# Triangle update in a pair-mixing block: the first operand's high rows turned channel by channel on 64 rows, and six operand buffers each loaded by one transfer over 128 rows

**Profiler page.** How to read it: one execution, slowest core, us unless ns; L and a number is a source line. 1 busy time by engine, 2 the same in 40 slices (tenths; PEclk the granted TensorE clock), 3 DMA queues, 4 the chain that set the end, 5 groups by cost and what they waited for, 6 DMA issues and landing times. The chain is left out here.

```text
span 1445.6 us, 32131 instructions
## 1 busy us (share of the span) xinstructions
PE 1351.6 (93%) x9880; PEld 1134.5 (78%) x9880; DVE 1221.8 (85%) x4099; ACT 981.9 (68%) x2295; POOL 1000.4 (69%) x1559
## 2 busy tenths in 40 slices
PE   6999999999999996898789999699999999999994
PEld 3887778877788876788666666499999999999984
DVE  7989898998898974776799999777888888888897
ACT  3888888888888883333366666345677677667773
POOL 4999999999999994444378888444555555555574
PEclk9999999999999998999999999799999999999998
DMA  9999999999999999999689996311222222322313
GB/s 219 222 257 257 257 248 253 247 253 257 240 257 258 254 254 255 288 280 274 186 261 292 297 291 207 107 45 44 88 70 78 84 78 74 88 74 74 88 45 88
DMA packets 358394, 270.63 MB, mean 187 GB/s; under 512 B 60720, under 2 KB 333074, under 8 KB 358226
## 3 DMA queue, kind: packets, MB, share of 16 engines
q1 hardware_dynamic: 356664, 267.90, 70.7%
q10 hardware_dynamic: 1290, 0.46, 0.2%
q0 software_dynamic: 272, 0.21, 0.1%
HBM read 174.17 MB, written 94.37 MB: 186 GB/s over the span
## 5 line engine op out<-in xcount | busy, mean ns | idle before, releaser
L1529 ACT ACTIVATE hT<-psH_d,b 128x512 f32<-128x512 f32 x288 | 197.8, 688 | 155.4 <-PE psH_d L1569 155.3
L658 PE MATMUL psZ_a<-w_all,xT_a 128*128 128x128 f32 x1728 | 230.0, 277 | 0.0
L658 PE MATMUL psZ_a<-w_all,xT_block 128*128 128x384 f32 x576 | 214.0, 495 | 5.4 <-DVE low_ab L727 5.4
L658 PEld LDWEIGHTS psZ_a<-w_all,xT_a 128*128 128x128 f32 x1728 | 209.8, 192 | 2.4 <-ACT xT_a L566 2.1
L582 ACT ACTIVATE sig_a<-psZ_a 128x256 f32<-128x256 f32 (+1 forms) x360 | 153.5, 426 | 79.6 <-PE psZ_a L658 49.0
L594 POOL TENSOR_SCALAR shared<-shared,coefs_early 128x128 f32<-128x128 f32 x468 | 203.4, 450 | 0.0
L645 PE MATMUL psT_a<-ident,shared 128*128 128x128 f32 x1152 | 186.3, 274 | 3.5 <-issue 2.0
L645 PEld LDWEIGHTS psT_a<-ident,shared 128*128 128x128 f32 x1152 | 141.1, 142 | 54.5 <-issue 26.7
L1223 DVE TENSOR_SCALAR shared<-shared,coef 128x128 f32<-128x128 f32 x288 | 179.1, 681 | 1.6 <-POOL xh_b L1603 1.6
L1596 POOL TENSOR_TENSOR u_d<-u_d,gamma 128x512 f32<-128x512 f32 x72 | 94.1, 1308 | 118.0 <-ACT u_d L1512 116.7
L1603 POOL TENSOR_TENSOR xh_b<-shared,b 128x512 f32<-128x512 f32 x72 | 93.4, 1297 | 105.5 <-DVE ffn_sum L1664 104.3
(11 more groups left out here) (231 smaller groups left out, 3161.7 us busy)
## 6 DMA issues: line engine op xcount, KB each, us to landing
shared<-in_x_dram SPq DMA_DIRECT2D x48, 512.0 KB, 5.6
scratch_xT<-xT_block SPq DMA_DIRECT2D x36, 512.0 KB, 5.3
shared<-scratch_xT SPq DMA_DIRECT2D x36, 512.0 KB, 5.1
scratch_x<-x_c SPq DMA_DIRECT2D x36, 512.0 KB, 3.9
shared<-scratch_x SPq DMA_DIRECT2D x36, 512.0 KB, 3.6
shared<-in_x_dram SPq DMA_DIRECT2D x48, 256.0 KB, 5.2
shared<-L_conv_protein_pair_dram SPq DMA_DIRECT2D x24, 512.0 KB, 7.0
shared<-in_L_conv_l_pair_dram SPq DMA_DIRECT2D x24, 512.0 KB, 8.6
```

The source lines that it names most:

```text
L658: ins = nc.tensor.matmul(out, turned_x(G, i, t0, size)[:, j * P:j * P + P], rhs[i], start=True, stop=True)
L1529: nc.scalar.activation(hT[:, S % 2, f, :], psH[:, f, :], ACT.Gelu, bias=s["b1"][:, f:f + 1]).then_inc(gelued, 1)
```

**Timings so far.**

- median of 3 runs: 1455.27 us (1450.34 to 1455.79)
- the profiled execution's own time: 1447.55 us
- its span in the trace: 1445.6 us
- PE busy: 1351.6 us (93%)
- DVE busy: 1221.8 us (85%)
- queue of nearly all DMA (q1): 267.90 MB, 70.7% of 16 engines' span
- triangle, first transpose to last sum: about 559 to 707 us
- mean granted clock of TensorE: 0.979

**Computes.**

```python
# N = 192, EC = 128 channels in, C = 64 channels of the triangle
zn = _ln(_ln_c(x), ln_g, ln_b); pp, lp, ip = (_ln(t, ln_g, ln_b) for t in (protein_pair, l_pair, inter_pair))
gate_proj = lambda x, Wg, bg, W, b: sigmoid(x @ Wg + bg) * (x @ W + b)
ab1, ab2, ab3 = (gate_proj(zn, Wg_k, bg_k, W_k, b_k) * zm for k in (1, 2, 3))
pp = gate_proj(pp, Wg2, bg2, W2, b2)
lp = gate_proj(lp, Wg1, bg1, W1, b1)
ip = gate_proj(ip, Wg1, bg1, W1, b1)
g = sigmoid(zn @ Wend + bend)
block = einsum('bikc,bkjc->bijc', pp, ab1) + einsum('bikc,bjkc->bijc', ab2, lp) + ab3 * ip
x = x + g * (_ln(block, lnc_g, lnc_b) @ Wsum + bsum) * zm
# then, on the 36,864 tokens of x: router over 8 experts, top 2 per batch row, GELU, layer norm, residual
```

**Patch.** The scratch tensors become two, one for low rows and one for high rows. In the high one, 64 rows of one operand lie above 64 rows of another (lp above ab1, pp above ab2), so that one transfer over 128 rows loads both. A group has six loads instead of nine. The second copy of ab1's high rows, shifted by one channel, which let one transpose turn two channels, is gone. Each channel's high rows are turned by a transpose of their own on rows 64 to 127. All six buffers of the first set now lie in the space of the first three inputs of the projection.

```diff
-OPERANDS = ("ab1_high", "ab1_low", "pp_low", "ab2_low", "lp_low", "mov_high", "sta_high")
+HIGH_OPERANDS = ("sta_high", "mov_high")
+HIGH_AT = {0: (64, 0), 1: (0, 1), 2: (0, 0)}
+OPERANDS = ("ab1_low", "ab2_low", "pp_low", "mov_high", "sta_high", "lp_low")
...
-    if name == "ab1_high":
-        return [(to(first, SPARE), view("s_ab", high, g)), (to(second, SPARE - 1), view("s_ab", high, g))]
-    if name == "mov_high":
-        return [(to(first), view("s_pp", high, g)), (to(second), view("s_ab", high, g + NCG))]
-    if name == "sta_high":
-        return [(to(second), view("s_lp", high, g))]
-    return [(to(), view({"ab1_low": "s_ab", "pp_low": "s_pp", "ab2_low": "s_ab", "lp_low": "s_lp"}[name], low,
-                        g + NCG * (name == "ab2_low")))]
-N_LOADS = 9
+    if name in HIGH_OPERANDS:
+        return bufs[name][:, lo:hi], d["s_high"][:, NCG * HIGH_OPERANDS.index(name) + g, lo:hi]
+    return bufs[name][:, lo:hi], d["s_low"][:, NCG * KINDS_B.index(name[:-4]) + g, lo:hi]
+N_LOADS = 6
...
-                sp.wait_ge(stored[0], 48 * NBLK)
-                load_operands(of_ab, *late)
-                sp.wait_ge(stored[1], 48 * NBLK)
-                load_operands(of_pp, *late)
-                sp.wait_ge(turned, NG_A * n + PASS_START[3] + STA_GROUPS)
-                load_operands(OPERANDS[6:], *early)
-                sp.wait_ge(stored[2], 48 * NBLK)
-                load_operands(of_lp + OPERANDS[6:], *late)
+                for i in range(3):
+                    sp.wait_ge(stored[i], 48 * NBLK)
+                    load_operands(OPERANDS[2 * i:2 * i + 2], *late)
...
-                wide, high = psT[:, Q % 2, 0, 0:2 * N], psT[:, Q % 2, 1, 0:2 * N]
-                ends = lambda ap: ap.rearrange("p (e j) -> p e j", e=2)[:, :, P:N]
-                for half, a in ((wide, 0), (high, P)):
+                halves = ((psT[:, Q % 2, 0, :], 0), (psT[:, Q % 2, 1, :], P))
+                for half, a in halves:
                     for e in range(2):
                         nc.tensor.transpose(half[:, N * e:N * e + P], row(par, "ab1_low", a, 2 * q + e), ident[:])
-                    ins = nc.tensor.transpose(ends(half), row(par, "ab1_high", a, 2 * q), ident[:])
+                for half, a in halves:
+                    for e in range(2):
+                        ins = nc.tensor.transpose(half[:, N * e + P:N * e + N], row(par, "sta_high", a, 2 * q + e)[64:P],
+                                                  ident[64:P, 64:P])
...
-                nc.vector.tensor_copy(sta_now[64:P, Q % 2], pair_of(sta_high, Q, slice(64, P))).then_inc(packed_dve, 1)
+                nc.vector.tensor_copy(sta_now[64:P, Q % 2], pair_of(sta_high, Q, slice(0, 64))).then_inc(packed_dve, 1)
...
-    d["s_ab"] = scratch("scratch_ab", (N, 2 * NCG, N * CC))
-    d["s_pp"] = scratch("scratch_pp", (N, NCG, N * CC))
-    d["s_lp"] = scratch("scratch_lp", (N, NCG, N * CC))
+    d["s_low"] = scratch("scratch_low", (P, len(KINDS_B) * NCG, N * CC))
+    d["s_high"] = scratch("scratch_high", (P, 2 * NCG, N * CC))
```

More of the change, by code:

```diff
@@ L359, in chain_step, with operand_load @@
     ins.then_inc(stepped, 1)
-OPERANDS = ("ab1_high", "ab1_low", "pp_low", "ab2_low", "lp_low", "mov_high", "sta_high")
+KINDS_B = ("ab1", "ab2", "pp", "lp")
+HIGH_OPERANDS = ("sta_high", "mov_high")
+HIGH_AT = {0: (64, 0), 1: (0, 1), 2: (0, 0)}
+OPERANDS = ("ab1_low", "ab2_low", "pp_low", "mov_high", "sta_high", "lp_low")
 OPERAND = N * CC
-SPARE = 16
-OPERAND_SIZES = [OPERAND + SPARE * (name == "ab1_high") for name in OPERANDS]
-OPERAND_AT = {name: sum(OPERAND_SIZES[:k]) + OPERAND_SIZES[k] - OPERAND for k, name in enumerate(OPERANDS)}
+OPERAND_AT = {name: k * OPERAND for k, name in enumerate(OPERANDS)}
 def operand_views(flat):
-    return {name: flat[:, sum(OPERAND_SIZES[:k]):sum(OPERAND_SIZES[:k + 1])] for k, name in enumerate(OPERANDS)}
-def operand_loads(bufs, d, name, g, a_lo, a_hi):
+    return {name: flat[:, at:at + OPERAND] for name, at in OPERAND_AT.items()}
+def operand_load(bufs, d, name, g, a_lo, a_hi):
     lo, hi = CC * a_lo, CC * a_hi
-    view = lambda name, rows, g: d[name][rows, bass.ds(g, 1), lo:hi].rearrange("b o c -> b (o c)")
-    to = lambda rows=slice(0, P), shift=0: bufs[name][rows, lo + shift:hi + shift]
-    low, high, first, second = slice(0, P), slice(P, N), slice(0, 64), slice(64, P)
-    if name == "ab1_high":
-        return [(to(first, SPARE), view("s_ab", high, g)), (to(second, SPARE - 1), view("s_ab", high, g))]
-    if name == "mov_high":
-        return [(to(first), view("s_pp", high, g)), (to(second), view("s_ab", high, g + NCG))]
-    if name == "sta_high":
-        return [(to(second), view("s_lp", high, g))]
-    return [(to(), view({"ab1_low": "s_ab", "pp_low": "s_pp", "ab2_low": "s_ab", "lp_low": "s_lp"}[name], low,
-                        g + NCG * (name == "ab2_low")))]
-N_LOADS = 9
-STA_GROUPS = -(-OPERAND // (PASSES[3][2] * CH))
+    if name in HIGH_OPERANDS:
+        return bufs[name][:, lo:hi], d["s_high"][:, NCG * HIGH_OPERANDS.index(name) + g, lo:hi]
+    return bufs[name][:, lo:hi], d["s_low"][:, NCG * KINDS_B.index(name[:-4]) + g, lo:hi]
+N_LOADS = 6
 def project_phase(nc, d, s):
@@ L401, in project_phase @@
         sem = lambda name: ctx.enter_context(nc.semaphore(name))
-        tiles_in = [s["shared"][:, SPARE + TPB * CH * i:SPARE + TPB * CH * (i + 1)].rearrange("p (t c) -> p t c", t=TPB)
+        tiles_in = [s["shared"][:, TPB * CH * i:TPB * CH * (i + 1)].rearrange("p (t c) -> p t c", t=TPB)
                     for i in range(len(PASSES))]
@@ L462, in load_operands @@
                 for name in names:
-                    for dst, src in operand_loads(s["operands"], d, name, 0, a_lo, a_hi):
-                        sp.dma_start(dst, src).then_inc(s["operands_loaded"][0], 16)
+                    sp.dma_start(*operand_load(s["operands"], d, name, 0, a_lo, a_hi)).then_inc(s["operands_loaded"][0], 16)
             def load_third(i, k, n):
@@ L472, in store_out @@
                     sp.wait_ge(multiplied, NG_A * n + PASS_END[i])
-                    dst, groups = (d["s_ab"], d["s_pp"], d["s_lp"])[i], (2 * NCG, NCG, NCG)[i]
-                    sp.dma_start(dst[0:P, :, bass.ds(CC * BLOCK_A * n, CC * BLOCK_A)],
+                    first, groups = NCG * KINDS_B.index(("ab1", "pp", "lp")[i]), (2 * NCG, NCG, NCG)[i]
+                    rows, k = HIGH_AT[i]
+                    high = d["s_high"][rows:rows + 64, NCG * k:NCG * k + groups]
+                    sp.dma_start(d["s_low"][:, first:first + groups, bass.ds(CC * BLOCK_A * n, CC * BLOCK_A)],
                                  low_out[i][:, 0:groups, :]).then_inc(stored[i], 16)
                     for h in range(2):
-                        sp.dma_start(dst[P:N, :, bass.ds(CC * BLOCK_A * n + CC * HALF_A * h, CC * HALF_A)],
+                        sp.dma_start(high[:, :, bass.ds(CC * BLOCK_A * n + CC * HALF_A * h, CC * HALF_A)],
                                      high_out[i][64 * h:64 * h + 64, 0:groups, :]).then_inc(stored[i], 16)
@@ L510, in last_body @@
                 early, late = (0, N - BLOCK_A), (N - BLOCK_A, N)
-                of_ab, of_pp, of_lp = (("ab1_high", "ab1_low", "ab2_low"), ("pp_low", "mov_high"), ("lp_low",))
                 for k in range(len(CHUNKS)):
@@ L780, in triangle_phase @@
         sem = lambda name: ctx.enter_context(nc.semaphore(name))
-        flats = [s["shared"], sb("operands_odd", [P, sum(OPERAND_SIZES)])]
+        flats = [s["shared"], sb("operands_odd", [P, len(OPERANDS) * OPERAND])]
         sets = [s["operands"], operand_views(flats[1])]
@@ L822, in _ @@
                 for name in OPERANDS:
-                    for dst, src in operand_loads(sets[g % 2], d, name, g, 0, N):
-                        sp.dma_start(dst, src).then_inc(loaded[g % 2], 16)
+                    sp.dma_start(*operand_load(sets[g % 2], d, name, g, 0, N)).then_inc(loaded[g % 2], 16)
             for packed in (turned, packed_act, packed_pool, packed_dve):
@@ L1751, in metaformer_kernel @@
         s["operands_loaded"] = [ctx.enter_context(nc.semaphore(f"loaded_{k}")) for k in ("even", "odd")]
-        s["shared"] = ctx.enter_context(nc.sbuf_tensor("shared", [P, SPARE + len(PASSES) * TPB * CH], F32))
+        s["shared"] = ctx.enter_context(nc.sbuf_tensor("shared", [P, len(PASSES) * TPB * CH], F32))
         s["operands"] = operand_views(s["shared"])
```

**Forecast.** The prediction took narrow operand loads to bound the triangle, with TensorE setting the pace after the change. Triangle loads -15 us, first group -1.5, transposes +6 and projection 0 made -10.5 us net: 1445 us, range 1436 to 1455.

**Outcome.** The edit hardly moved the run time (-0.32%).

The changed kernel took 1447.02 us (median of 20 runs, 1444.63 to 1451.09), the kernel before 1451.6 us over 20 runs (1445.96 to 1457.18). The ratio is 0.9968, 95% interval 0.9957 to 0.9979: 4.6 us faster, where 10.5 us had been forecast. The profiled execution has a span of 1446.2 us, that of the kernel before 1445.6 us; two single executions differ by more than the gain, so the traces are compared stretch by stretch, and the time comes from the medians. The trace of the kernel before is of one of its quicker executions (1447.55 us).

The account below looks back on a forecast made before the run.

Parts of the forecast that it names:

- Loads over 64 rows run at half the rate and set the triangle's pace: Triangle: narrow loads at about 210 GB/s make a group's loads 17 us against 15.8 us of matmul work; removing this: -15 us.
- the named waits: Triangle: of 15 us above the matmul floor, 5.2 us and 5.6 us are TensorE's waits for the last load.
- The transposes' cost: Triangle: four half-column transposes replace two, plus some for switching to 64 rows; 0.2 us x 32 pairs = +6 us.
- The rival in the prediction: Triangle: 64-row transposes don't overlap, some 0.28 us each, +29 us against 16.5 gained, 1467 us; slower given 0.08.
- The seam: Before the triangle: first group no longer waits for a late narrow 352 KB load within its 9.4 us; -1.5 us.
- The projection: Stage before the triangle: it stores as many bytes in equal pieces, so its time changes by 0.
- All 32 pairs were charged with the cost of the transposes: Triangle: the extra 0.2 us was counted for each of the 32 channel pairs, +6 us.
- The class given 0.66: Whole kernel: faster by over 0.5%, chance 0.66; within 0.5% had 0.26 and slower 0.08.

**Why the prediction was right on the loads and wrong on the size.**

The main cause of the outcome: inside the triangle the wide loads gain 15.8 us and the new transposes cost 16.5 us, so that stretch is 0.7 us longer than before (147.2 against 146.5 us from its first transpose to its last product), where a net gain of 9 us had been forecast for it. With six transposes a pair kept and the wide loads put in (a kernel that leaves out the right high rows for every second channel), the triangle took 130.7 us and the kernel 1432.5 us against 1450.64 us.

The 4.6 us that are left as a gain are explained only in part. TensorE waits 4.1 us instead of 9.4 us before the triangle, and this seam is 5.4 us shorter (3.6 against 9.0 us). With the first group's loads made narrow again and nothing else touched, the seam was back at 7.0 us and the ratio to the kernel before at 0.9989 (0.997 to 1.0008), against 0.9968 (0.9957 to 0.9979) for the change: some 3 us, with overlapping intervals. The two profiled executions don't show the 4.6 us at all: against the seam's 5.4 us stand a projection that ends 3.5 us later, the triangle's 0.7 us and 1.8 us after it, so the span is 0.6 us longer. The trace of the kernel before is of a quick execution (1447.55 us, granted clock 0.979); 21 others took 1450.64 us in the median at clocks of 0.973 to 0.979, while the changed kernel's 20 ran at 0.978 to 0.982. So slower executions of the kernel before may also lose clock after the waits in its triangle, which the change removes. No trace of such an execution was taken, and this rival to the seam is open.

- **Loads over 64 rows run at half the rate and set the triangle's pace.** Right. It had been read from windows with all DMA engines busy at 414 and at 207 GB/s. After the change the loads run at 416 to 422 GB/s in full windows, the queues are idle between groups, and no transpose inside the triangle waits on a load. The gain was put at 15 us and measured 15.8 us. The rest of it beside the named waits had been put down to slower clock and restart, and the rows bear out the clock: in two stretches right after TensorE was busy for 2.82 and 2.27 us of 5, the granted clock was 0.66, and with the wide loads it is 1.00 throughout there. The packets are not smaller in the slow stretch (205 for 1.04 MB against 375 for 2.07 MB in 5 us); but the number of loads fell with their narrowness, from nine to six, and was not varied alone. The Trainium skill ("SBUF — State Buffer", "Door 1: The DMA port swizzle") says that the rows of a transfer decide how many of the 16 ports it reaches, and that rows 0 to 63 or 64 to 127 alone reach 8. By that rule a narrow load has half the rate of a wide one; the trace agrees, with 207 against 414 GB/s.
- **The transposes' cost, put at 0.2 us a pair and 6 us in all.** This step failed: it is 0.56 us a pair (4.51 against 3.95 us) and 16.5 us over the triangle. Two terms were mis-sized. A transpose of 64 rows writes half the columns but keeps a slot of at least 0.11 us (starts 0.11 to 0.15 us apart), so four for two cost 0.23 us, the upper end of what had been allowed. The going over to 64 rows and back costs another 0.33 us a pair, for which next to nothing had been put in. With full transposes in place of those on 64 rows, eight in all, a pair took 4.18 us and the kernel 1438.32 us against 1450.64 us, so this part is due to the 64 rows and not to the number. The rival in the prediction, 0.28 us for each such transpose and 1467 us, was too dark: they do overlap.
- **Where the cost of the 64 rows sits.** Next to the kernel with eight full transposes, the four 128-row transposes before the change of rows take 0.53 us to the next start instead of 0.44 us, the four on 64 rows 0.58 us instead of 0.45 us, and the first product after the way back 0.44 us instead of 0.32 us.
- **The seam, put at -1.5 us for one load of 352 KB.** Right in sign, mis-sized: the seam is 5.4 us shorter. With the first group's lp and ab1 high rows (one load of 704 KB) issued late, it was 1.4 us longer than in the changed kernel, as sized. The rest had been overlooked: the same half-rate transfers stood in the queue ahead of the last loads here too. With four of the five made narrow again, the load of lp's high rows among them and late, the seam was at 7.0 us. The fifth narrow load, the second copy of ab1's high rows, was not put back, and the remaining 2.0 us were not tried.
- **The projection, put at 0.** Open. All five kernels with the new scratch tensors end their projection later (551.3 to 553.9 us) than the two with the old ones (550.2 and 550.7 us). One trace each can't tell a cost of the layout from the spread between runs; it was not tried. If 1 to 3 us of it are real, projection, seam and triangle add up to a gain of 2 to 4 us, beside the 4.6 us measured with an interval of 3.0 to 6.2 us.
- **All 32 pairs were charged with the cost of the transposes.** Right for this order of things, in which the loads are off the path. Under the old loads the same transposes made the triangle only 6.0 us longer (the kernel took 1453.52 against 1450.64 us), because two thirds of their time fell into waits; with the wide loads nothing hides them.
- **The time.** At 1447.02 us it lay in the range of 1436 to 1455 us and 2 us from the 1445 us forecast, but luck had a part in that: the forecast started from 1455.27 us, the median of three runs, and over 20 runs that kernel takes 1451.6 us. A start 3.7 us too high hid most of a gain 5.9 us too large. The class given 0.66, faster by over 0.5%, did not come: it was 0.32%.

**What to carry to other kernels.**

Read the DMA share and the rate together: a full share at half the usual rate points to transfers over half of the rows, and packing two half operands into one 128-row transfer took 15.8 us out of the triangle here. When that puts the matmul engine on the path, every slot it had hidden counts, so price what you add to it in full: here a change of the rows in use cost more than the extra transposes themselves. Turning all 128 rows and overwriting the unneeded columns by a later transpose kept the loads' gain and cost 0.33 us a pair less than the 64-row form.

**What the runs showed of the hardware that was not expected.**

A float32 transpose of 64 rows to 64 columns takes the same slot on TensorE, about 0.11 us, as one of 128 by 128. Changing from 128 to 64 rows and back in each turn cost 0.33 us a pair (4.51 against 4.18 us). Loads over 128 rows from HBM ran at 416 to 422 GB/s over whole windows of 5 us in the changed kernel; in the kernel before, the stretch read as loads over 64 rows ran at 207 GB/s with the DMA engines 0.90 busy.
